# A nine-layer audio tower on one core: the graph layer's head as one block, longer gaps for the sort's exchanges, and an end in four pieces

### What does this kernel compute?

```
h = _L0_tok_ref(...)                       # x[32, 250, 64] -> h[32, 242, 64]
h = h + _L1_attn_ref(_layernorm(h), ...)   # the sort of the edges runs beside this layer
...
h = h + _L3_attn_ref(_layernorm(h), ...)
h = h + _L3_ffn_ref(_layernorm(h), ...)

# _L3_ffn_ref
hh = (x_flat @ W_gat).reshape(M, 4, 4)
a_src = (hh * att_src).sum(-1); a_dst = (hh * att_dst).sum(-1)
e = leaky_relu(a_src[src] + a_dst[dst], 0.2)      # every edge, and one loop at every node
ee = exp(e - segment_max(e, dst)[dst])
alpha = ee / segment_sum(ee, dst)[dst]
agg = segment_sum(hh[src] * alpha[:, :, None], dst).reshape(M, 16) + b_gat
scores = layernorm(agg, ln_gamma, ln_beta).reshape(M, 4, 4).mean(1)
w = softmax of the two largest of the 4 scores, 0 elsewhere
out = sum over e of w[e] * (gelu(x @ W1[e] + b1[e]) @ W2[e] + b2[e])
```

### What does the change do?

Three stretches are altered.

1. The sort's exchanges: both parts are stored first and then both are loaded, with a semaphore for each part. The empty slots after an exchanged step are 5 in place of 2, those after the sign step 6 in place of 2. A step within a partition is 2 instructions over all 2,048 columns in place of 4 over halves.
2. The graph layer's head: the zeroes are written during the gated attention, and one load block with the norm and one block for the rest take the place of six blocks. The attention vectors are folded into the projection's weights (24 columns per token half, block-diagonal in `wd`), four samples are turned and projected per step, and the tables are stored and read back in halves between which the key cutting runs. The experts' weights are loaded in the same load block.
3. The end: the gathers, the gates, the blend and the store of the result go in four pieces of 16 tiles. The sum of four experts is two additions in place of a strided reduction.

```diff
-        stepped, bounced, swapped = sem("merges_stepped"), sem("keys_stored"), [sem(f"keys_swapped{s}") for s in range(SUBS)]
+        stepped = sem("merges_stepped")
+        bounced, swapped = ([sem(f"keys_{n}{s}") for s in range(SUBS)] for n in ("bounced", "swapped"))
...
-                stored = 0
                 by_half = lambda ap: ap.rearrange("p (d s w) -> p d s w", d=2, s=SUBS)
-                for (_, way), part, count in swaps_of(steps):
-                    sp.wait_ge(stepped, count)
-                    sizes = dict(d=2, h=2, l=1 << way, w=W // 2 // SUBS)
-                    for half in range(2):
-                        sp.dma_start(k["bounce"][part].rearrange("(a d h l w) -> (a d) h l w", **sizes)[:, half], by_half(keys[0][:, :])[:, half, part, :]).then_inc(bounced, 16)
-                    stored += 32
-                    sp.wait_ge(bounced, stored)
-                    for d in range(2):
-                        sp.dma_start(by_half(keys[1][:, :])[:, d, part, :], k["bounce"][part].rearrange("(a d h l w) -> a d (h l) w", **sizes)[:, d]).then_inc(swapped[part], 16)
+                moves = swaps_of(steps)
+                for n in range(0, len(moves), SUBS):
+                    for (turn, way), part, count in moves[n:n + SUBS]:
+                        sizes = dict(d=2, h=2, l=1 << way, w=W // 2 // SUBS)
+                        sp.wait_ge(stepped, count)
+                        for half in range(2):
+                            sp.dma_start(k["bounce"][part].rearrange("(a d h l w) -> (a d) h l w", **sizes)[:, half], by_half(keys[0][:, :])[:, half, part, :]).then_inc(bounced[part], 16)
+                    for (turn, way), part, _ in moves[n:n + SUBS]:
+                        sp.wait_ge(bounced[part], 32 * (turn + 1))
+                        for d in range(2):
+                            sp.dma_start(by_half(keys[1][:, :])[:, d, part, :], k["bounce"][part].rearrange("(a d h l w) -> a d (h l) w", **sizes)[:, d]).then_inc(swapped[part], 16)
                 sp.wait_ge(stepped, nth[-1])
...
+                wide = k["heads"][0:1 << SORT_BITS, :].rearrange("(p q w) n -> q p (w n)", p=128, q=4)
+                for q in range(4):
+                    sp.dma_start(wide[q], zeros[:, :]).then_inc(zeroed, 16)
+                sp.wait_ge(zeroed, 64)
...
-        steps += [("sign", size, 0, sub, None) for sub in range(SUBS)] + [None, None]
+        steps += [("sign", size, 0, sub, None) for sub in range(SUBS)] + [None] * 6
         for bit in range(size - 1, -1, -1):
             swap = None
             if bit >= FREE_BITS - 1:
                 where[halved], swap, halved = where[bit], (swaps, where[bit]), bit
                 swaps += 1
-            steps += [("pass", size, bit, sub, swap) for sub in range(2 * SUBS)]
+            steps += [("pass", size, bit, sub, swap) for sub in range(2 * SUBS if swap else 2)]
             if bit >= FREE_BITS:
-                steps += [None, None]
+                steps += [None] * 5
...
-        part, top = divmod(sub, 2)
-        x, z = (keys[c][:, part * (1 << FREE_BITS - 1):(part + 1) * (1 << FREE_BITS - 1)].rearrange("p (b d w) -> p b d w", d=2, w=1 << bit) for c in (held, 1 - held))
+        x, z = (keys[c][:, :].rearrange("p (b d w) -> p b d w", d=2, w=1 << bit) for c in (held, 1 - held))
         if sub == 0:
             v.wait_ge(stepped, n)
-        ins = v.tensor_tensor(z[:, :, top, :], x[:, :, 0, :], x[:, :, 1, :], ALU.max if top else ALU.min)
+        ins = v.tensor_tensor(z[:, :, sub, :], x[:, :, 0, :], x[:, :, 1, :], ALU.max if sub else ALU.min)
...
-            load_all(nc, ctx, "g1", [(w[:, :], A["L3_ffn_W_gat"])], norm=(k["norm"], h, xn))
-            ch = k["lanes"].chain(["x", "turn", "xT", "feat", "out"], PAIRS)
...
-                        v.tensor_tensor(prod[q][:, :, :], src[:, :, 0:HE], repeat(att[:, q, :], TILES), ALU.mult).then_inc(summed, 1)
-                    for q, dst in enumerate((a_, bm[:, :, :])):
-                        v.wait_ge(summed, 2 + q)
-                        v.tensor_reduce(dst, prod[q][:, :, :].rearrange("p t (n e) -> p t n e", n=NHD), AX.X, ALU.add).then_inc(summed, 1)
...
+                wa, wd = sb("wa", [128, COLS]), sb("wd", [128, NT, COLS])
+                prod = sb("prod", [128, 2, HE])
+                xq = [sb(f"xq{c}", [128, GROUPED * TP]) for c in both]
+                load_all(nc, ctx, "ei", [(wa[q * C:(q + 1) * C, 0:HE], A["L3_ffn_W_gat"]) for q in range(NT)] + [
+                    (att[:, q, :], row(A[f"L3_ffn_att_{n}"].rearrange("h e -> (h e)")).to_broadcast([128, HE])) for q, n in enumerate(("src", "dst"))] + [
+                    (best[:, :], ordered.rearrange("(p n) -> p n", p=128)), (signs[:, :], k["signs"]),
+                    (falls[:, :], k["falls"].to_broadcast([128, CH])), (pivots[:, :], row(pivot_rows).to_broadcast([128, ED // BLK])),
...
-                        sp.wait_ge(zeroed, 16 * (NHD + 2))
+                    [(wd[:, :, :], 0.0), (brow[:, whole, :], 0.0), (none[:, 0:RUN], 0.0), (none[:, RUN:REC], NEG), (before[:, :], -1.0)] + [
+                    (xT[c][C:CA, :], 1.0) for c in both], norm=(k["norm"], h, xn))
...
+                        def turn(g):
+                            c, i = g % LANES, g // LANES
+                            pe.wait_ge(made[c], fe.before(i))
+                            for j in range(GROUPED):
+                                t = (g * GROUPED + j) * NT
+                                ins = pe.transpose(low_ps[:, c, j * TP:(j + 1) * TP], xn[:, t:t + NT, :].rearrange("p t c -> p (t c)"), ident[0:TP, 0:TP])
+                            ins.then_inc(made[c], 1)
+
+                        def project(g):
+                            c, i = g % LANES, g // LANES
+                            pe.wait_ge(made[c], made_at(i, "xq"))
+                            if g == 0:
+                                pe.wait_ge(low_step, low_after("weights"))
+                            for j in range(GROUPED):
+                                ins = pe.matmul(low_ps[0:TP, 2 + c, j * NT * COLS:(j + 1) * NT * COLS], xq[c][:, j * TP:(j + 1) * TP],
+                                                wd[:, :, :].rearrange("p t n -> p (t n)"), start=True, stop=True)
+                            ins.then_inc(made[c], 1)
+
+                        turn(0)
+                        for g in range(PASSES):
+                            if g + 1 < PASSES:
+                                turn(g + 1)
+                            project(g)
...
+                        for g in range(PASSES):
+                            c, i = g % LANES, g // LANES
+                            a.wait_ge(made[c], made_at(i, "turn"))
+                            a.activation(xq[c][:, :], low_ps[:, c, 0:GROUPED * TP], ACT.Copy).then_inc(made[c], 1)
...
+                        for half in range(2):
+                            tiles, nodes = slice(half * TILES // 2, (half + 1) * TILES // 2), slice(half * M // 2, (half + 1) * M // 2)
+                            for c in both:
+                                sp.wait_ge(made[c], made_at((half + 1) * PASSES // LANES // 2 - 1, "out"))
+                            sp.dma_start(by_token(rows)[:, tiles, :], src[:, tiles, :]).then_inc(rows_out, 16)
+                            sp.wait_ge(rows_out, 16 * (2 * half + 1))
+                            if half:
+                                sp.wait_ge(kept_in, 16)
+                            sp.dma_start(half_of(kept, half).rearrange("k c i f -> k c (i f)"), rows[nodes, :].rearrange("(c k i) f -> k c (i f)", k=TP, i=HI)).then_inc(kept_in, 16)
+                            sp.dma_start(by_token(drows)[:, tiles, :], bm[:, tiles, :]).then_inc(rows_out, 16)
+                            sp.wait_ge(rows_out, 16 * (2 * half + 2))
+                        sp.dma_start(brow[:, 0:whole, :], drows[0:whole * 128, :].rearrange("(t p) n -> p t n", p=128)).then_inc(stored, 16)
+                        sp.dma_start(brow[0:M - whole * 128, whole, :], drows[whole * 128:M, :]).then_inc(stored, 16)
...
+                        def take(g):
+                            c, i = g % LANES, g // LANES
+                            tiles = slice(g * GROUPED * NT, (g + 1) * GROUPED * NT)
+                            made_ps = low_ps[0:TP, 2 + c, 0:GROUPED * NT * COLS].rearrange("p (t n) -> p t n", n=COLS)
+                            v.wait_ge(made[c], made_at(i, "feat"))
+                            v.tensor_copy(src[:, tiles, :], made_ps[:, :, 0:SRC])
+                            v.tensor_copy(bm[:, tiles, :], made_ps[:, :, SRC:COLS]).then_inc(made[c], 1)
+
+                        v.tensor_tensor(prod[:, :, :], repeat(wa[:, 0:HE], 2), att[:, :, :], ALU.mult).then_inc(low_step, 1)
+                        v.wait_ge(low_step, low_after("weighed"))
+                        v.tensor_reduce(wa[:, HE:COLS].rearrange("p (q n) -> p q n", q=2), prod[:, :, :].rearrange("p q (n e) -> p q n e", n=NHD), AX.X, ALU.add).then_inc(low_step, 1)
```

(149 more changed lines are left out.)

265 lines of the change are left out of this document (128 added, 137 removed).

### What did one profiled run look like?

How to read it: one execution, slowest core, us unless ns; L and a number is a source line. 1 busy time by engine, 2 the same in 40 slices (tenths; PEclk the granted TensorE clock), 3 DMA queues, 4 the chain that set the end, 5 groups by cost and what they waited for, 6 DMA issues and landing times. The chain is left out here.

```text
span 13551.0 us, 171328 instructions
## 1 busy us (share of the span) xinstructions
PE 10661.0 (79%) x48749; PEld 6945.7 (51%) x48749; DVE 9015.7 (67%) x32001; ACT 5350.7 (39%) x12889; POOL 1381.1 (10%) x1365
## 2 busy tenths in 40 slices
PE   2596678887596899999999999999894266566663
PEld 2486567665385455555555555555792133233331
DVE  7777667667577788888888888886664133233334
ACT  2463345554243455555555555555451000000000
POOL 0000000000000000000000000000002635433331
PEclk6797889998798999999999999999896577677776
DMA  0000010110000343444444434443003412222212
GB/s 5 11 1 6 25 40 32 52 57 30 2 1 7 97 100 101 97 102 101 97 101 99 101 100 97 103 102 86 2 1 81 31 35 45 36 40 40 40 33 62
DMA packets 499361, 744.78 MB, mean 55 GB/s; under 512 B 162375, under 2 KB 402472, under 8 KB 477763
## 3 DMA queue, kind: packets, MB, share of 16 engines
q1 hardware_dynamic: 417849, 638.51, 18.7%
q0 software_dynamic: 45920, 29.04, 2.8%
q10 hardware_dynamic: 34688, 66.66, 1.8%
HBM read 459.01 MB, written 84.54 MB: 40 GB/s over the span
## 5 line engine op out<-in xcount | busy, mean ns | idle before, releaser
L1840 PE MATMUL pm_out<-pm_w,pm_tab 128*128 128x484 f32 x8192 | 3997.3, 569 | 0.2 <-DVE pm_w L2084 0.2
L1945 ACT ACTIVATE pm_e<-pm_sums 128x484 f32<-128x484 f32 x4096 | 2316.2, 573 | 1374.8 <-PE pm_sums L1855 1339.4
L2084 DVE SCALAR_TENSOR_TENSOR pm_w<-pm_sums,pm_e 128x484 f32<-128x484 f32 x4096 | 2655.3, 649 | 85.1 <-ACT pm_e L1945 68.7
L1840 PEld LDWEIGHTS pm_out<-pm_w,pm_tab 128*128 128x128 f32 x8192 | 1558.8, 191 | 1008.9 <-issue 733.6
L1855 PE MATMUL pm_sums<-pm_mv,pm_pick 96*128 96x484 bf16 x4096 | 1509.0, 369 | 20.0 <-DMA pm_mv<-pm_parts 20.0
L2995 DVE TENSOR_TENSOR g_picked<-g_lookup,g_mask 128x1024 f32<-128x1024 f32 x112 | 137.1, 1224 | 1905.7 <-PE g_lookup L2847 835.0
L2815 POOL DMA_INDIRECT g_got<-gat_sources,ed_idx x1152 | 1133.6, 984 | 1391.7 <-DVE g_msg L3081 1019.2
L2847 PE MATMUL g_lookup<-g_onehot,ed_parts 121*128 121x512 bf16 x2688 | 707.0, 410 | 291.9 <-issue 263.4
L2940 ACT ACTIVATE g_got<-g_ps 128x128 f32<-128x128 f32 x112 | 31.0, 277 | 2187.6 <-remote 1120.4
L2847 PE MATMUL g_lookup<-h,ed_parts 121*128 121x512 bf16 x2688 | 702.7, 410 | 237.9 <-issue 234.3
L2860 PE MATMUL g_ps<-g_folds,g_picked 128*128 128x16 f32 x1792 | 260.8, 279 | 619.9 <-issue 425.4
(11 more groups left out here) (591 smaller groups left out, 19257.5 us busy)
## 6 DMA issues: line engine op xcount, KB each, us to landing
pm_tab<-in_L_ffn_tables SPq DMA_DIRECT2D x128, 2048.0 KB, 8.0
pm_mv<-pm_parts SPq DMA_DIRECT2D x3072, 60.5 KB, 2.4
g_spread_low<-gat_low_and_high_rows ACTq DMA_DIRECT2D x112, 512.0 KB
gat_bounce<-a_keys SPq DMA_DIRECT2D x140, 256.0 KB
a_keys<-gat_bounce SPq DMA_DIRECT2D x140, 256.0 KB
pm_gb<-pk_threshold_rows SPq DMA_DIRECT2D x128, 242.0 KB, 7.7
gat_running<-g_rec SPq DMA_DIRECT2D x16, 1536.0 KB
g_got<-gat_sources,ed_idx POOLq DMA_INDIRECT x1152
```

The source lines that it names most:

```text
L1840: pe.matmul(out[:, hd % 2, 0:CHUNK], tab[hd % 2][:, t, :], w[:, t % NW, :], start=(t == 0), stop=(t == KT - 1)).then_inc(used, 1)
L1945: a.activation(e[:, t % NW, :], sums[:, t % NB, 0:CHUNK], ACT.Exp).then_inc(exp_ready, 1)
L2084: v.scalar_tensor_tensor(out=w[:, t % NW, :], in0=sums[:, t % NB, 0:CHUNK], scalar=0.0, in1=e[:, t % NW, :], op0=ALU.is_gt, op1=ALU.mult). ...
```

### How fast was the old version?

| | before |
|---|---|
| median of 3 runs | 13,549.1 us (13,547.4 to 13,560.8) |
| the profiled execution | 13,552.8 us, its span 13,551.0 us |
| PE / DVE / ACT / POOL busy | 79% / 67% / 39% / 10% |
| mean granted TensorE clock | 0.873 |
| second attention's 512 slots | about 1,490 to 3,266 us |
| graph layer's head | 10,172 to 10,363 us |
| end, from the first gather | 13,366 to 13,551 us |

### What was predicted before the run?

The prediction took TensorE to bound the second attention, latency the head, and VectorE the end once in pieces. Gains of 130 + 96 + 60 = 286 us off 13,549 gave 13,263 us, range 13,180 to 13,345 us.

### Faster or slower?

New time over old: 0.9773, so faster.

| | before | after |
|---|---|---|
| median | 13,553.5 us (8 runs, 13,547.4 to 13,564.3) | 13,245.3 us (8 runs, 13,242.3 to 13,260.6) |
| ratio | | 0.9773, 95% interval 0.9763 to 0.9784 |
| span of the profiled execution | 13,551.0 us | 13,242.8 us |
| mean granted TensorE clock | 0.873 | 0.882 |

What follows compares the result with a forecast made beforehand.

Steps and rivals of the forecast that it cites:

- the sort: Second attention: longer gaps shorten VectorE's 241 us of waits for returning keys; a gain of 130 us.
- the head: Graph layer's head: 191 us, nearly all latency of block after block, becomes 95 us; a gain of 96 us.
- the end: After the edge loop: three quarters of the gates, blend and store start under the gathers; a gain of 60 us.
- The strongest way to a slower kernel: Sort's seven merges: stores sharing DMA engines delay each other, 242 us more, giving 13,635 us; chance of slower 0.02.

### Why was the prediction right, and which terms were mis-sized?

The prediction of 13,263 us (13,180 to 13,345) held: 13,245.3 us, 308 us less than the 13,553.5 us of before, ratio 0.9773 (0.9763 to 0.9784). That its sum of 286 us came so close is in part luck: the sort gave 47 us more than forecast and the head 13 us more, the end 43 us less, and the edge loop, which the prediction left out, happened to be 9 us shorter in this trace (the rest was 4 us longer).

- **The main cause is the sort's exchanges in the second attention.** The prediction read that stage as 1,531 us of undisturbed work and 245 us lost, almost all of it VectorE waiting 241 us for keys that come back from memory (in each of 35 exchanges the sort sends its keys out and back in two parts). This is right. In the changed kernel these waits are 68.6 us and the stage is 177 us shorter. With the sort's part of the change alone the waits fell to 69.8 us, the stage from 1,843.7 to 1,663.9 us, and the kernel took 198 us less (177 to 221). With only that part undone the waits were back at 240.5 us and the kernel was 131 us faster than before in place of 308 (each against the kernel before on its own chip).
- **The term for it was too small**: 130 us, where the stage got 177 us shorter. The prediction took the three more empty slots after an exchanged step (a slot is one of the stage's 512 heads, 3.0 us) for what they cover, and nothing for the new order (both parts stored, then both loaded), whose stores it expected to delay each other. With the longer gaps and the merged steps in the old order the stage was 138 us shorter; the new order on top gave 42 us more.
- **The strongest way to a slower kernel** was that the two parts' stores delay each other by 17.3 us in each of 14 exchanges, 242 us more. The traces don't show that. At the first exchange a part's store released its load after 13.2 us in either order. The delay that there is falls on the first part's load, 11.6 us in place of 3.3; with the new order and the old gaps it left the stage 15 us shorter and not longer. Seven slots between a part's store and its use take up most of it. Nor is 17.3 us a store's own length. It was read from a second part's store, issued 1.2 us behind the first part's load; the first part's store of that same exchange took 10.0 us, and the second part's, in the new order, 9.6 us.
- **The empty slots are free.** The stage has 512 slots whatever the sort does, TensorE bounds it at 2.99 us a slot, and the sort needs 476 of them after the change. A gap is lost only if the sort then no longer fits. The steps within a partition, 1.22 us in one slot in place of 0.68 us, made room for the gaps: 105 bits of which 70 stay within a partition, and these need 140 slots in place of 280.
- **The TensorE clock** rose in this stage from 0.92 to 0.98 as granted, and its matmuls were busy 1,463 us in place of 1,494. In both kernels it is 1.00 where no exchange disturbs. So by an estimate from these two sums up to 32 us of the 177 may have come through the clock, which the prediction didn't name; no run separates it from the waits.
- **The head** was put at 95 us after the change (its three terms add to 97) and took 81.9 us, down from 191.0: 109 us in place of 96. It was latency of six blocks in a row. Loads under the norm took 23.1 us where 25 were forecast and half of the projections 13.5 where 12 were; the mis-sized term is the storing and reading of the tables in halves, about 60 us forecast and 45.3 measured.
- **The end is the step that failed**: 60 us forecast, 16.8 us found (186.0 to 169.2 us). The prediction had three pieces of 23 us worked on under the gathers. Only the first was. Its gathered rows came 44.8 us after the end's first instruction, and with the 9.9 MB of loads issued later they came after 22.8 us: the loads held them back by 22 us. Then it took 49.1 us, where the others took 23.4. These 22 and 26 us cover the 43 that are missing. With all pieces started after the last gather, the first took 23.4 us too and the end 184.6 us, so that one slow piece under the gathers is worth 15 of the 17 us. With the sort's part undone and the end as changed, the first piece took 33.8 us and the end 154.5, so the gain of this part isn't a fixed number.
- **What made that piece slow is open.** Its steps came mostly every 1.40 us from 13,123 to 13,158 us, also after the large loads had ended near 13,140 us. In the kernel with the sort's part undone it was a mixture of fast and slow steps. With the loads issued later the steps ran every 0.46 us beside the gathers and the loads. Neither GpSimd's issuing nor the loads account for it by themselves.
- **The edge loop**, whose instructions are the same, was 9 us shorter. That isn't an effect to be claimed: in the profiles of eight kernels on three chips, all with the same loop, it took from 2,914 to 3,002 us.

### What carries over to other kernels?

If small work rides in the slots of a larger loop, its transfers need a distance in slots, and slots are free as long as the small work still fits into the loop: divide the transfer's time by the undisturbed slot's time, and space the use by that. Here the overlap of two transfers paid little before that distance was there (15 us, in place of 42 us with it), because the first part came back later for it. When a tail is cut into pieces so that it can start under a stream of small transfers, ask when the first piece's data really lands beside the large loads that were issued with it, and put the late-needed loads neither ahead of it nor so late that they become the wait.

### What did the runs show of the hardware that was not expected?

**Some exchanges ran on two DMA engines' worth of bandwidth.** Both kinds move the same 512 KB a part. DMA of the changed kernel, by windows: busy time of the engines, clock, and in the last two columns the mean busy share of 16 DMA engines and GB/s; a slow exchange's stores, then a fast exchange.

```profile
1487.00:1499.00 12.00, 11.21 (x64) 8.35 (x63) 8.10 (x27) 8.10 (x18) 0.00 (x0) 1.00 0.13 44
2895.60:2898.60 3.00, 2.60 (x19) 2.10 (x18) 1.63 (x7) 1.37 (x3) 0.00 (x0) 1.00 0.74 253
```

The kernel before has stores of three kinds, each alone in its window:

```profile
1484.20:1496.10 11.90, 11.36 (x62) 8.51 (x62) 7.09 (x22) 8.23 (x18) 0.00 (x0) 0.98 0.13 45
1669.50:1676.70 7.20, 6.04 (x41) 5.01 (x40) 5.61 (x23) 6.10 (x11) 0.00 (x0) 1.00 0.23 71
1901.50:1905.50 4.00, 4.00 (x26) 3.31 (x26) 3.90 (x13) 2.80 (x8) 0.00 (x0) 1.00 0.44 126
```

A share of 0.13 is 2.1 engines out of 16, and a part's store took 13.2 us in it (1,486.4 to 1,499.6 us in the changed kernel). The kinds differ only in how the 128 partitions are cut into outer and inner dimensions: in the slowest the target's outermost dimension has two rows, and in the stores of the second and third window four and eight. The Trainium skill, on the page "DMA: Bandwidth & Descriptors", in the section "Why a DMA increments its semaphore by 16 and not by 1", says that a transfer is spread over the largest number of engines up to 16 that divides the slowest dimension of both sides. The shares of 0.13, 0.23 and 0.44 agree with two, four and eight engines (0.125, 0.25 and 0.5 of 16). The same exchange with its dimensions in another order wasn't tried.

**A quarter of the elements is not a quarter of the time.** At the end, a step over 121x1024 took 1.23 us in the kernel before and one over 121x256 takes 0.42 us: 0.81 us for 768 elements, so 1.05 ns for each and 0.15 us besides. Four pieces pay that four times: 4 x 23.4 us are 94 us, where the one pass from the last gather to the last addition took 85 us (13,450.7 to 13,535.6 us), although the sum over the experts became cheaper. The Trainium skill, on the page "VectorE: DVE Perf Modes", in the section "The TRN2 errata — SBUF-src ops pay a fixed extra latency per instruction", states that a VectorE instruction that reads SBUF pays a fixed cost besides, and these rows agree with it.
